# A state-space stage of one token group and a tile layer of another, merged slot by slot into one stage

### What does this kernel compute?

```python
x = x + 0.5 * _L1_ffn_ref(_layernorm(x), ...)    # 8 experts, top 2, silu(gate) * up, inner width 256
x = x + _L1_attn_ref(_layernorm(x), ...)         # state-space mixer, 16 states, causal convolution of 4
x = x + 0.5 * _L1_ffn_ref(_layernorm(x), ...)
x = x + 0.5 * _L2_ffn_ref(_layernorm(x), ...)
x = x + _L2_attn_ref(_layernorm(x), ...)
x = x + 0.5 * _L2_ffn_ref(_layernorm(x), ...)
x = x + 0.5 * _L3_ffn_ref(_layernorm(x), ...)    # the tile layer, below
x = x + _L3_attn_ref(_layernorm(x), ...)
x = x + 0.5 * _L3_ffn_ref(_layernorm(x), ...)

def _L3_ffn_ref(x, ...):
    q, k, v = x @ Wq + bq, x @ Wk + bk, x @ Wv + bv
    attn = softmax(einsum('bqh,bkh->bqk', q, k) * scale)
    x = x + einsum('bqk,bkh->bqh', attn, v) @ Wo + bo
    gates = softmax(x @ Wg + bg)                       # 8 experts, all used
    hmid = relu(einsum('bsh,ehd->bsed', x, W1) + b1)   # inner width 512
    eout = einsum('bsed,edh->bseh', hmid, W2) + b2
    return x + einsum('bse,bseh->bsh', gates, eout)
```

### What does the change do?

The loop becomes a pipeline over groups. The first half of group 0 runs alone, then the loop runs three times with the second half of one group and the first half of the next, and the second half of the last group runs alone. The two groups have their own residual tiles (`x_res` and `x_second`), and after each pass `hand_on` copies one into the other. In the loop one stage is new: `Beside` takes the state-space stage of one group and the first tile layer of the other, both rewritten as generators, and puts on each engine a slot of the one and a slot of the other in turn. Each half has its own semaphores and four PSUM banks, and the tile layer its own part of a larger arena. Elsewhere in the program these two stages run by themselves (`Alone`). The other stages of a pass stay whole; their order within it changes. The weights of the tile layer are loaded once and stay; those of the first expert layer, which shared their place, are now read in blocks of four units through two buffers, in each of its stages. `x`, `n` and `nT` of the second group cost three more SBUF tensors.

```diff
...
@@ -35,7 +35,8 @@
 GT = TOKENS // GROUPS
 T = GT // P
 NB = GT // SEQ
-ARENA = 18176
+ARENA = 20800
+BESIDE_AT = 15488
 PAGE = 8192
 STAGE_SEMS = 72
 
...
         self.weights_in = ctx.enter_context(nc.semaphore("weights_in"))
+        self.x_second = ctx.enter_context(nc.sbuf_tensor("x_second", [P, T, D], F32))
+        self.n_beside = ctx.enter_context(nc.sbuf_tensor("n_beside", [P, T, D], F32))
+        self.nT_beside = ctx.enter_context(nc.sbuf_tensor("nT_beside", [P, GT], F32))
         self.own_sems = {e: ctx.enter_context(nc.semaphore(f"own_{e}")) for e in ("act", "dve", "pool")}
...
+
+    def __init__(self, kit, x, beside):
+        self.kit, self.nc, self.ctx, self.x, self.beside = kit, kit.nc, kit.ctx, x, beside
+        self.identb, self.maskb, self.selb = kit.identb, kit.maskb, kit.selb
+        if beside:
+            self.n, self.nT, self.arena = kit.n_beside, kit.nT_beside, kit.arena[:, BESIDE_AT:]
+            self.bank = [kit.bank[i] for i in (4, 5, 6, 7, 6, 7, 6, 7)]
+        else:
+            self.n, self.nT, self.arena, self.bank = kit.n, kit.nT, kit.arena, kit.bank
+
+    @property
+    def own(self):
+        return self.kit.own_beside if self.beside else self.kit.own
...
+
+    def __init__(self, fore, back, lead):
+        self.fore, self.back, self.lead = fore, back, lead
+
+    def merge(self, fore, back):
+        for n, _ in enumerate(fore):
+            for _ in range(self.lead[n] if n < len(self.lead) else 1):
+                next(back, None)
+        for _ in back:
+            pass
+
+    def tensor(self, pe):
+        self.merge(self.fore.tensor(pe), self.back.tensor(pe))
+
+    def scalar(self, act):
+        self.merge(self.fore.scalar(act), self.back.scalar(act))
+
+    def vector(self, dve):
+        self.merge(self.fore.vector(dve), self.back.vector(dve))
+
...
             self.load(eng, g + 2)
+
+    def hand_on(self, eng, name, g, store):
+
+        k = self.k
+        if name == "sp":
+            if store:
+                eng.wait_ge(k.out_done, 16)
+                eng.sem_clear(range(k.out_done.num, k.out_done.num + 1))
+                eng.sem_inc(k.sem("out_free"), 1)
+            eng.wait_ge(k.next_in, 16)
+            eng.sem_clear(range(k.next_in.num, k.next_in.num + 1))
+            eng.sem_inc(k.sem("next_here"), 1)
+        elif name == "dve":
+            own = k.own["dve"]
+            if store:
+                eng.wait_ge(k.sem("out_free"), 1)
+                own.step(k.nc.vector.tensor_copy(k.x_out[:, :, :], k.x_second[:, :, :]))
+            own.step(k.nc.vector.tensor_copy(k.x_second[:, :, :], k.x[:, :, :]))
+            eng.wait_ge(k.sem("next_here"), 1)
+            k.nc.vector.tensor_copy(k.x[:, :, :], k.x_next[:, :, :])
+        k.end(eng, name)
+        if name == "sp":
+            if store:
+                eng.dma_start(self.dst[:, bass.ds(g, 1)].rearrange("p o t d -> p (o t) d"), k.x_out[:, :, :])\
+                    .then_inc(k.out_done, 16)
+            self.load(eng, g + 3)
+
+    def last(self, eng, name, g):
+
+        k = self.k
...
+        for _ in self.tensor_units(pe, aside):
+            pass
+
+    def scalar(self, act, aside={}):
+        for _ in self.scalar_units(act, aside):
...
         k, nc = self.k, self.k.nc
 
         def up(u):
+            if self.arrives:
+                self.arrives(pe, u)
...
@@ -378,8 +522,9 @@
             down(u)
             if u in aside:
                 aside[u](pe)
-
-    def scalar(self, act, aside={}):
+            yield
+
+    def scalar_units(self, act, aside={}):
         k, nc = self.k, self.k.nc
         for u in range(self.U):
             act.wait_ge(self.s("up_ready"), u + 1)
...
 
-    def __init__(self, kit):
-        self.k = kit
+
+    UNIT, BLOCK = 3 * P, 4
+
+    def __init__(self, kit, weights):
+        self.k, self.weights = kit, weights
         mem = Arena(kit)
+        self.block = [mem(self.BLOCK * self.UNIT) for _ in range(2)]
...
-                       down=lambda u: kit.row("L1f_down", u * D, (u + 1) * D),
+                       first=lambda u: part(u, 0), second=lambda u: part(u, 1), down=lambda u: part(u, 2),
                        bias1=lambda u: kit.row("L1f_gate_b", u, u + 1),
-                       bias2=lambda u: kit.row("L1f_up_b", u, u + 1), use=self.router.use)
+                       bias2=lambda u: kit.row("L1f_up_b", u, u + 1), use=self.router.use, arrives=self.arrives)
+
+    def arrives(self, pe, u):
+        if u % self.BLOCK == 0:
+            c = u // self.BLOCK
+            pe.wait_ge(self.k.sem(f"block_in{c % 2}"), 16 * (c // 2 + 1))
 
     def tensor(self, pe):
         self.norm.tensor(pe, self.k.bank[7])
...
+        n = self.BLOCK * self.UNIT
+        for c in range(16 // self.BLOCK):
+            if c >= 2:
+                sp.wait_ge(self.k.sem("down_done"), self.BLOCK * (c - 1))
+            sp.dma_start(self.block[c % 2], self.weights[:, c * n:(c + 1) * n])\
+                .then_inc(self.k.sem(f"block_in{c % 2}"), 16)
 
...
         self.norm = Norm(kit, mem, kit.x, 1e-5)
+        qk_at = mem.at
         self.qT, self.kT, self.aT = mem(GT), mem(GT), mem(GT)
         self.v = mem(T, D)
         self.mx, self.sum, self.rec = mem(T), mem(T), mem(T)
         self.p = mem(NB, 2, SEQ)
         self.pT = mem(NB, 2, SEQ)
-        self.router = Router(kit, mem, kit.nT, "L3f_", False, 0.5)
+        self.router = Router(kit, mem, kit.nT, "L3f_", False, 0.5, bias_bank=7)
+        assert mem.at + (BESIDE_AT if kit.beside else 0) <= ARENA, mem.at
+
+        mem.at = qk_at
         self.mlp = Mlp(kit, mem, kit.nT, 32, 4, "plain", ACT.Relu,
...
@@ -699,13 +870,16 @@
             nc.tensor.matmul(o, k.nT[:, t * P:(t + 1) * P], k.w("L3f_Wv"), start=True, stop=False)
             ins = nc.tensor.matmul(o, ones, k.w("L3f_bv"), start=False, stop=True)
         ins.then_inc(k.sem("v_made"), 1)
+        yield
         pe.wait_ge(k.sem("qk_kept"), 2)
+        pe.wait_ge(k.sem("v_kept"), 1)
         for s in range(NB):
             for i in range(2):
                 ins = nc.tensor.matmul(b[3 + s][:, i * SEQ:(i + 1) * SEQ],
...
@@ -726,19 +900,28 @@
             nc.tensor.matmul(o, self.aT[:, t * P:(t + 1) * P], k.w("L3f_Wo"), start=True, stop=False)
             ins = nc.tensor.matmul(o, ones, k.w("L3f_bo"), start=False, stop=True)
         ins.then_inc(k.sem("attn_out"), 1)
+        yield
         pe.wait_ge(k.sem("x1"), 1)
         for t in range(T):
             ins = nc.tensor.transpose(b[7][:, t * P:(t + 1) * P], k.n[:, t, :], k.w("ident"))
         ins.then_inc(k.sem("x1_turned"), 1)
         pe.wait_ge(k.sem("x1T"), 1)
         self.router.tensor(pe)
-        self.mlp.tensor(pe, {1: self.router.tensor_bias})
+        yield
+        pe.wait_ge(k.sem("logits_shifted"), 1)
+
+        yield from self.mlp.tensor_units(pe, {1: self.router.tensor_bias, 3: self.bias_taken})
+
+    def bias_taken(self, pe):
+        pe.wait_ge(self.k.sem("bias_used"), 1)
 
     def scalar(self, act):
         k, nc, b = self.k, self.k.nc, self.k.bank
         self.norm.scalar(act, b[7])
+        yield
         act.wait_ge(k.sem("q_made"), 1)
         nc.scalar.activation(self.qT, b[0][:, :], ACT.Identity, bias=k.w("L3f_bq")).then_inc(k.sem("qk_kept"), 1)
+        yield
         for s in range(NB):
             act.wait_ge(k.sem("neg_max"), s + 1)
             for i in range(2):
...
+        yield
+        yield
         pe.wait_ge(k.sem("C_parts"), 3)
-        for n in range(self.N + 1):
-            if n < self.N:
+        pe.wait_ge(k.sem("z_silu"), 1)
+        for step in range(self.STEPS):
+            n = step - 1
+            if 0 <= n < self.N:
                 if n >= 2:
                     pe.wait_ge(k.sem("hc"), n - 1)
-                nc.tensor.matmul(b[5 + n % 2][:, :], k.selb[:, n * P:(n + 1) * P], self.parts,
+                nc.tensor.matmul(b[n % 2][:, :], k.selb[:, n * P:(n + 1) * P], self.parts,
                                  start=True, stop=True).then_inc(k.sem("C_row"), 1)
-            if n >= 1:
-                pe.wait_ge(k.sem("hc"), n)
-                nc.tensor.matmul(b[4][:, :], k.w("ident"), self.hc[(n - 1) % 2], start=(n == 1), stop=(n == self.N),
+            yield
+            n = step - 3
+            if 0 <= n < self.N:
+                pe.wait_ge(k.sem("hc"), n + 1)
+                nc.tensor.matmul(b[2][:, :], k.w("ident"), self.hc[n % 2], start=(n == 0), stop=(n == self.N - 1),
                                  skip_group_check=True).then_inc(k.sem("y_sum"), 1)
+            yield
         pe.wait_ge(k.sem("gated"), 1)
         for t in range(T):
-            ins = nc.tensor.matmul(b[0][:, t * D:(t + 1) * D], self.g[:, t * P:(t + 1) * P], k.w("L1a_Wout"),
+            ins = nc.tensor.matmul(b[3][:, t * D:(t + 1) * D], self.g[:, t * P:(t + 1) * P], k.w("L1a_Wout"),
                                    start=True, stop=True)
         ins.then_inc(k.sem("out_made"), 1)
 
+    STEPS = N + 3
...
+        for n in range(self.STEPS):
```

(150 more changed lines are left out.)

138 lines of the change are left out of this document (72 added, 66 removed).

### Where does the old version spend its time?

How to read it: one execution, slowest core, us unless ns; L and a number is a source line. 1 busy time by engine, 2 the same in 40 slices (tenths; PEclk the granted TensorE clock), 3 DMA queues, 4 the chain that set the end, 5 groups by cost and what they waited for, 6 DMA issues and landing times.

```text
span 3891.5 us, 53406 instructions
## 1 busy us (share of the span) xinstructions
PE 2887.8 (74%) x21072; PEld 1979.8 (51%) x21128; DVE 1760.5 (45%) x4611; ACT 1191.9 (31%) x2074; POOL 486.4 (12%) x484
## 2 busy tenths in 40 slices
PE   4565667386587976868878789598786886879768
PEld 3453444384255644634645456256554553556446
DVE  3525453533754154265533533744235247542442
ACT  2125453021431324333223233431223224313242
POOL 0261110061310001021100000301000003100000
PEclk9687889598797898988868889697798997868989
DMA  3240001150010000101000001010000010100001
GB/s 106 97 114 6 11 5 35 47 167 11 0 45 2 1 1 1 40 1 44 2 1 1 1 1 40 1 44 2 1 1 1 1 40 0 45 1 1 1 1 39
DMA packets 48604, 92.88 MB, mean 24 GB/s; under 512 B 4161, under 2 KB 36929, under 8 KB 46273
## 3 DMA queue, kind: packets, MB, share of 16 engines
q1 hardware_dynamic: 37104, 80.74, 5.8%
q0 software_dynamic: 11264, 8.92, 1.5%
HBM read 78.90 MB, written 12.32 MB: 23 GB/s over the span
## 4 chain that ended last, share of the span: by engine, by line
PE 56%; DVE 19%; ACT 8%; DMA 6%; issue 5%; POOL 3%; SPq 1%; POOLq 1%; DVEq 1%; ACTq 0%; another core or an unknown queue 0%
PE bank L366 10%; PE bank L353 10%; PE bank L311 3%; DMA between<-x_out 3%; PE bank L355 2%; DVE arena L983 2%; DMA between<-arena,route_index 2%; POOL between L1846 2%; PE bank L2106 1%; PE bank L314 1%; PE bank L2836 1%; ACT arena L919 1%; ACT arena L1317 1%; PE bank L1228 1%; PE bank L2800 1%
## 5 line engine op out<-in xcount | busy, mean ns | idle before, releaser
L366 PEld LDWEIGHTS bank<-weights_page,arena 128*128 128x128 f32 x3200 | 418.8, 192 | 202.7 <-issue 167.8
L366 PE MATMUL bank<-weights_page,arena 128*128 128x128 f32 x3200 | 425.1, 277 | 10.0 <-DVE arena L410 5.4
L353 PE MATMUL bank<-nT,weights_page 128*128 128x512 f32 x800 | 425.9, 617 | 0.0
L311 PE MATMUL bank<-ident_bf 128*128 128x256 bf16 x1440 | 243.3, 347 | 201.7 <-SPq L115 181.4
L302 POOL TENSOR_TENSOR arena<-arena,weights_sb 128x4 f32<-128x4 f32 x64 | 64.7, 1010 | 2413.1 <-DVE arena L288 1853.9
L311 PEld LDWEIGHTS bank<-ident_bf 128*128 128x128 bf16 x1440 | 173.9, 124 | 264.6 <-issue 212.8
L532 DVE SCALAR_TENSOR_TENSOR x_res<-bank,arena,x_res 128x128 f32<-128x128 f32 x512 | 143.6, 343 | 349.5 <-PE bank L366 349.5
L390 ACT ACTIVATE arena<-bank,weights_sb 128x512 f32<-128x512 f32 x288 | 197.8, 687 | 287.6 <-PE bank L353 286.9
L892 PE MATMUL bank<-arena,weights_sb 128*128 128x512 f32 x128 | 111.4, 967 | 135.0 <-DVE arena L993 135.0
L320 ACT COPY nT<-bank 128x512 f32<-128x512 f32 x60 | 35.2, 586 | 552.8 <-PE bank L314 552.8
L410 DVE SCALAR_TENSOR_TENSOR arena<-bank,weights_page,arena 128x512 f32<-128x512 f32 x128 | 96.1, 750 | 170.3 <-ACT arena L395 154.5
(11 more groups left out here) (529 smaller groups left out, 5646.5 us busy)
## 6 DMA issues: line engine op xcount, KB each, us to landing
arena<-L_experts SPq DMA_DIRECT2D x32, 768.0 KB, 4.5
weights_page<-weights_L3f SPq DMA_DIRECT2D x16, 1024.0 KB, 7.8
weights_page<-weights_L1f SPq DMA_DIRECT2D x20, 788.0 KB, 6.6
x_next<-between SPq DMA_DIRECT2D x18, 256.0 KB, 2.9
weights_sb<-weights_resident SPq DMA_DIRECT2D x7, 609.5 KB, 7.9
between<-x_out SPq DMA_DIRECT2D x12, 256.0 KB, 2.4
n_and_scores<-arena SPq DMA_DIRECT2D x8, 288.0 KB, 2.4
weights_page<-weights_first SPq DMA_DIRECT2D x3, 727.5 KB, 9.8
```

Of the source, the lines that this page charges most:

```text
L311: nc.tensor.matmul(bank[:, 0:2 * P], k.identb[:, 0:P], k.identb[:, 0:2 * P], start=True, stop=True)
L353: ins = nc.tensor.matmul(k.bank[u % 2][:, :], self.first(u), self.src[:, :], start=True, stop=True)
L366: ins = nc.tensor.matmul(out, self.h[u % 2][:, t * P:(t + 1) * P], self.down(u), start=(i == 0 and t == 0), stop=last and not self.extra, ...
```

### How fast was the old version?

| what | value |
|---|---|
| median of 3 runs | 3907.36 us (3882.57 to 3911.58) |
| profiled execution, its own time | 3893.32 us |
| its span | 3891.5 us |
| mean granted TensorE clock | 0.835 |
| TensorE matmul busy | 2887.8 us (74%) |
| VectorE busy | 1760.5 us (45%) |
| ScalarE busy | 1191.9 us (31%) |
| GpSimd busy | 486.4 us (12%) |
| the chain that ended last | TensorE 56%, VectorE 19%, ScalarE 8%, DMA 6% |

### What did the forecast say?

The two stages run in sequence, each bound by one engine (VectorE, TensorE); merged, TensorE bounds the steps. Savings of 105 us for three stages and 10 from the clock, less a few for copies: 3907 less 110, 3797 us, range 3735 to 3860.

### What happened to the run time?

The kernel now needs 3.2% less time.

The kernel now takes 3771.91 us (median; 3759.98 to 3777.14) where the kernel before takes 3895.79 us over the runs beside it: a ratio of 0.9676, with a 95% interval of 0.9624 to 0.9729. That is 124 us, or 3.2%, faster. The profiled execution went from a span of 3891.5 to one of 3775.4 us, 116 us less.

A forecast was written before the change was run, and what follows sets the result against it.

The forecast's parts named there:

- The mechanism: Three of four state-space and tile layer pairs: a VectorE-bound stage laid over a TensorE-bound one; about 175 us become about 140.
- 105 were expected: Three merged stages: each lasts about 140 us instead of about 175, saving 35 a time, 105 for three.
- TensorE becomes the bound in the steps: Merged scan steps: with two units a step TensorE needs 3.5 + 1.35 = 4.85 us; VectorE needs 2.9 + 0.6 and fits.
- The fear that a wait of one half would hold up the other: Merged stage: in-order engines make a step 8 us, the stage 190 us, the time 3950 us; slower by over 1% given 0.06.
- a step takes 4.85 us, 16 of them 78 us, and that 12 us follow: Merged stage after its preambles: sixteen steps make 78 us; two emptying steps and the tail add 12.
- the two preambles, 27 and 36 us, take 46 us and 4 us to fill: Start of the merged stage: preambles share VectorE, waiting slot by slot; 46 of 27 + 36 us remain, plus 4 filling.
- a fuller TensorE holds its clock up into the next stage: Stages behind the merged ones: TensorE's clock stays up, saving a few us each, say 10 in all.
- the extra copies cost a few us: Pipeline over groups: the extra copies were put at a few us.
- the streaming of weights in blocks is hidden: First expert layer: loading weights in blocks should hide behind its norm and units; page loads that go were hidden already.

### Why was the prediction right, and which of its terms were off?

The prediction was 3797 us (3735 to 3860), faster; the kernel took 3771.9 us. The mechanism is the one that was argued. That the number came so close is in part luck, as errors of opposite sign cancel: the three merged stages save 142 us where 105 were expected, a gain of 10 us from the clock did not come, and about 16 us of longer tile layers were missed. The sum also started from 3907 us, where the runs beside the result gave 3895.8.

**The main cause.** A stage bound by VectorE (state-space, 82 us) and a stage bound by TensorE (tile layer, 91 us) now run side by side in 126 us. With the two put back in sequence and all else of the change kept, the kernel took 3922.8 us, 151 us more, and 0.66% more than the kernel before (0.43 to 0.89%). So the overlap is the whole gain of 124 us, and more; the rest of the change costs.

**That TensorE becomes the bound in the steps: right.** Ten steps show TensorE busy for 45.59 of 45.80 us at clock 1.00, while VectorE, full before, is busy for 33.32. With TensorE's sum of the states cut to a quarter of its columns, the step fell from 4.57 to 3.94 us with TensorE still full. The fear that a wait of one half would hold up the other, as every engine runs both in one order, did not come true in the steps: 4.57 us is the plain sum of TensorE's work. It did come true once in each merged stage, ahead of the first scan: the input of that scan is ready 46.9 us after the start of the stage, but in VectorE's order the tile layer's bias and the input of the second scan stand first, VectorE waits 6.62 us for that bias, and the scan starts at 52.2 us, some 5 us late. Whether the stage would end sooner without that was not tried. The Trainium skill, "TensorE: Matmul & The Clock Gate", in the section "Architectural detail: the array is 16× 32×32, not 1× 128×128", has ScalarE and VectorE as strict first-in-first-out queues, while TensorE's queue can pull weight loads ahead of products in flight. The trace agrees for VectorE, whose rows alternate between the two halves as the program has them, the late first scan included.

**That a step takes 4.85 us, 16 of them 78 us, and that 12 us follow: this is the term that was mis-sized.** From the first scan to the start of the next stage it took 73.5 to 75.2 us, where the prediction had 90. Two errors add up. TensorE's share of the state-space step had been scaled from a stretch at clock 0.67 (2.0 us to an estimated 1.35); at clock 1.00 it is 0.86 + 0.22 = 1.08 us, for busy times hold modelled ends that overlap the next row (rows of 1.02 and 0.38 us here, 1.40 us in all), while the distance between starts does not. And filling and emptying were counted on top of 16 full steps. But the first units start 10 us before the first scan and the 32 units are used up before the last steps, so the 15 gaps between the scans take 66.3 us in all, the early ones 4.36, 2.38, 4.90 and 3.30 us, and 7 to 9 us follow the start of the last scan. Each merged stage saved 47 us, not 35: 142 us for the three, not 105.

**That the two preambles, 27 and 36 us, take 46 us and 4 us to fill: right within some 2 us.** The first scan came 52.2 us after the start of the stage. With the tile layer's preamble laid undivided behind the other it came after 66.2 to 68.8 us, and the kernel took 3822.6 us, 51 us more. That VectorE limits this part holds for 14 us of it, in which it was busy for 13.48; the 21 us before that have TensorE busy for 18.86, and in the 8 us behind no engine was full.

**That a fuller TensorE holds its clock up into the next stage, for 10 us: wrong.** The expert stage behind the merged one takes 55.0, 54.0 and 56.2 us, against 53.2 to 54.3 before. The merged stage ends with 9.6 us in which TensorE is busy for 5.30 us at clock 0.66, much as the state-space stage before ended (5.12 us at 0.69). The first 20 us of the next stage have the same clock, before and then after:

```profile
2525.00:2545.00 20.00, 17.83 (x88) 11.62 (x89) 9.25 (x45) 5.30 (x8) 1.02 (x1) 0.88 0.00 1
```

```profile
2183.00:2203.00 20.00, 18.04 (x89) 11.72 (x90) 9.43 (x46) 5.31 (x8) 1.02 (x1) 0.89 0.22 80
```

The Trainium skill, "TensorE: Matmul & The Clock Gate", in the section "Part 1: The HAM clock gate", names a throttled default of 1.2 GHz and a busy state of 2.4 GHz that activity grants and idleness takes back. The trace agrees: 0.50 (the 1.2 GHz level) at the end of the merged stage's preamble, after 14 us in which TensorE was busy for 9.01, and 1.00 in the steps. The clock at the start of the next stage went with the end of this one here, not with its full middle.

**That the extra copies cost a few us: right, but a larger cost was missed.** Handing a group on takes one copy more than before, of 0.43 us. But the prediction took the tile layer by itself as unchanged. It now has four PSUM banks there too, and waits for v ahead of the scores, for the logits ahead of the units, and for the bias behind the third unit. The five executions took 473 us where five of the kernel before take 457. With the eight banks given back to them, the first four took 89.9 to 90.7 us instead of 92.7 to 95.7, and the kernel took 3756.3 us, 15.6 us less by the medians, about 3 us a layer. Little of that is the waits themselves: where the granted clock was alike (1.00 at the start, 0.83 over 40 us), the layer took 91.1 us with four banks and 90.7 with eight. The rest goes with the clock, which was 0.70 where the layer with four banks took 95.7 us.

**That the streaming of weights in blocks is hidden: right.** With the handing on of the groups, the eight expert stages take 448 us before and 450 after, and no product in them waits for a load.

**Left open.** The first expert stage of the first group starts 8 us later than before. 6.3 of them are there already when the stage ahead of it starts (756.2 against 749.9 us), behind stages whose work the change leaves as it is; four variants of the changed kernel, which do the same work up to there, reach that point at 753.4 to 760.3 us. In that stage the first product of the experts waits 7.57 us for its weights instead of 4.96. The page that is loaded just before is now that of the tile layer (4 x 1024 KB instead of 4 x 788 KB). Whether that load is the cause was not tried, nor whether the waits of the four-bank tile layer bring its lower clock about.

### What carries over to other kernels?

Look for two stages with different limiting engines that belong to independent data, and size the merged stage by adding up, engine by engine, what a step of both costs at the full clock: here TensorE's 4.58 us a step was the answer, and the in-order queues took nothing from it in the steps. Where one half enters its steps while the other is still in its preamble, look at what stands ahead in an engine's order: here a wait of the tile layer made the first scan some 5 us late. Count the filling of a pipeline once: work of the other half that runs during it is gone from the steps. If a stage is squeezed into fewer buffers or banks for the sake of the overlap, try the roomy form for the places where it runs by itself; here that was worth about 3 us in each of five by the medians, 0.5 us of it at a like clock.

### What did the runs show of the hardware?

Not expected: the scan on VectorE takes 1.77 us in one merged step and 1.22 us in the next, over the same 514 columns. In the kernel before, the first and the last of a stage's 16 scans took 1.23 and 1.22 us and the 14 between them 1.77. GpSimd in the changed kernel, beside a scan that takes 1.77 us from 2129.21 and one that takes 1.22 us from 2132.51:

```profile
2128.72 1.18 POOL L1245 TENSOR_TENSOR arena<-arena 128x512 f32<-128x512 f32 x1 [2.91 <-ACT arena L1147]
2129.97 1.00 POOL L1248 COPY arena<-arena 128x2 f32<-128x2 f32 x1
...
2133.29 1.42 POOL L1245 TENSOR_TENSOR arena<-arena 128x512 f32<-128x512 f32 x1 [2.33 <-ACT arena L1147]
2134.78 0.19 POOL L1248 COPY arena<-arena 128x2 f32<-128x2 f32 x1
```

The slow scan starts while the GpSimd sum runs (2128.72 to 2129.90), and the small copy behind that sum, 0.19 us where no scan runs, takes 1.00 us and ends with the scan at 2130.97. The fast scan starts with GpSimd idle, and the sum that starts beside it takes 1.42 us instead of 1.18. By these rows each of the two is held up by whichever began first. The Trainium skill, "SBUF — State Buffer", in the section "SBUF: two separate sides", describes the port pair that VectorE and GpSimd share as an exclusive lock, which also binds a VectorE operation with two SBUF inputs against a GpSimd operation that reads SBUF. These rows agree; no run here took the GpSimd work away to show it. In the merged steps TensorE is the bound, so it should cost nothing there. In the state-space stage by itself VectorE is full, and 14 scans that are 0.55 us longer make an estimated 7.7 of its 82 us, if GpSimd is what holds them up.
